# ScalarE makes four of sixteen products with C, on states turned by TensorE

## What was changed

ScalarE takes the products of n = 1, 5, 9, 13, GpSimd those of n = 2, 6, 10, 14, VectorE the other eight. For a unit of ScalarE, TensorE transposes the states into the two C banks one unit after the scan (`turn`), so that time lies on the partitions and C is one value per partition; ScalarE multiplies each bank back into the ring slot by a column of C (`scale=`), the first bank two units after the scan and the second three; TensorE then adds the slot up with an identity matmul, without a transpose. TensorE makes the columns of C once per sequence (`columns_c`). The sums of the units of ScalarE and GpSimd come four units after the scan, not two, so the order of the sums is a list of its own. Of ScalarE's pieces below, `times_c(q, j)` is its product, `turn` is TensorE's transpose, and the branch on ON_ACT is in `acc`. Two of the gate's logits and some of ScalarE's other work move by one step.

```diff
+LAG_LONG = 4
-POOL_C = (2, 5, 8, 11, 14)
+POOL_C = (2, 6, 10, 14)
+ACT_C = (1, 5, 9, 13)
...
+        C_USES = []
+        for q in UNIT:
+            if q not in NTH_POOL and q not in ON_ACT:
+                C_USES.append(q)
+            if q in LOGITS_AT:
+                C_USES.append(("LG", LOGITS_AT[q]))
+            if q - 1 in ON_ACT:
+                C_USES += [("T", q - 1, 0), ("T", q - 1, 1)]
...
+        def sum_step(q):
+
+            last_step_of_half = (q // UPH + 1) * UPH + 1
+            return min(q + (LAG_LONG if q in NTH_POOL or q in ON_ACT else LAG), last_step_of_half)
...
+            def times_c(q, j):
+                b, h, n = UNIT[q]
...
+                states = ring[:, q % RING, :].rearrange("p (e t d) -> p t e d", e=2, t=LB)
+                c = ("T", q, j)
+                act.wait_ge(C_full, C_USE[c] + 1)
+                for i in range(2):
+                    t = 2 * j + i
+                    last = a_.activation(states[:, t, :, :], c_bank(c)[:, i * 2 * P:(i + 1) * 2 * P].rearrange("p (e d) -> p e d", e=2),
+                                         ACT.Identity, scale=CT[:, b % 2, t, n:n + 1])
+                last.then_inc(hc_act, 1)
...
                     exp_dA(b * UPB + s)
-                    if s == 2:
+                    if b * UPB + s - 2 in ON_ACT:
+                        times_c(b * UPB + s - 2, 0)
+                    if b * UPB + s - 3 in ON_ACT:
+                        times_c(b * UPB + s - 3, 1)
+                    if s == 0 and not rest:
+                        columns_c(0)
+                    if s == 1:
                         soft(b, 1)
...
-                    if s == 6 and rest:
+                    if s == 7 and rest:
                         zs_T(b, (0, 1))
...
+            def turn(q):
+
+                pe.wait_ge(scan_done, 2 * q + 2)
+                for j in range(2):
+                    c = ("T", q, j)
+                    if C_USE[c] > 1:
+                        pe.wait_ge(*c_free(c))
+                    for i in range(2):
+                        for e in range(2):
+                            at = e * L + (2 * j + i) * P
+                            last = t_.transpose(c_bank(c)[:, (2 * i + e) * P:(2 * i + e + 1) * P], ring[:, q % RING, at:at + P], ident[:, :])
+                    last.then_inc(C_full, 1)
...
+                if q in ON_ACT:
+                    rows = ring[:, q % RING, :].rearrange("p (e t d) -> p t e d", e=2, t=LB)
+                    for j in range(2):
+                        pe.wait_ge(hc_act, NTH_ACT["T", q, j] + 1)
+                        last = t_.matmul(yT[:, 2 * j:2 * j + 2, :].rearrange("p t (e d) -> p t e d", e=2), ident[:, :], rows[:, 2 * j:2 * j + 2, :, :],
+                                         start=False, stop=False, skip_group_check=True)
+                    last.then_inc(acc_done, 1)
+                    return
...
-                    if q >= LAG:
-                        acc(q - LAG)
+                    if q - 1 in ON_ACT:
+                        turn(q - 1)
+                    for p in SUMS:
+                        if sum_step(p) == q:
+                            acc(p)
```

More of the change, by code:

```diff
@@ L77, in mamba_block @@
         bc_rows = sb("bc_rows", [C_HI + DS, L])
+        CT = sb("CT", [P, 2, LB, DS])
         xdbl = sb("xdbl", [XR, 2, L], f32r)
@@ L96, in mamba_block @@
         ident_ok, diag_ok = sem("ident_ok"), sem("diag_ok")
+        hc_act = sem("hc_act")
         exp_done, dbu_done, scan_done, C_full, hc_dve, hc_pool, acc_done = (sem(n) for n in
@@ L121, in mamba_block @@
         USES = ["W0", "W1", "T0.0", "T1.0", "X0.0", "X1.0", "XPT", "DTT"]
-        USES += [f"{n}.0" for n in ("XP", "DT0", "DT1", "DT2", "DT3")]
+        USES += [f"{n}.0" for n in ("XP", "DT0", "DT1", "DT2", "DT3", "CT")]
         for b in range(NB):
@@ L130, in mamba_block @@
             USES += [f"{n}.{b - 1}" for n in ("G0", "G1") if rest]
-            USES += [f"{n}.{b + 1}" for n in ("XP", "DT0", "DT1", "DT2", "DT3") if nxt]
+            USES += [f"{n}.{b + 1}" for n in ("XP", "CT", "DT0", "DT1", "DT2", "DT3") if nxt]
             USES += [f"{n}.{b - 1}" for n in ("G2", "G3") if rest]
@@ L188, in mamba_block, with c_bank, c_free @@
         ON_POOL = [q for q in UNIT if UNIT[q][2] in POOL_C]
-        ON_DVE = [q for q in UNIT if UNIT[q][2] not in POOL_C]
+        ON_ACT = [q for q in UNIT if UNIT[q][2] in ACT_C]
         NTH_POOL = {q: j for j, q in enumerate(ON_POOL)}
[L193 to L196, removed]
+        LOGITS_AT = {2 * UPB + 3: 0, 3 * UPB + 3: 1, 3 * UPB + 24: 2}
+        C_USES = []
[6 more added lines that the diff above has]
+                C_USES += [("T", q - 1, 0), ("T", q - 1, 1)]
+        C_USE = {c: j for j, c in enumerate(C_USES)}
+        BY_ACT = [c for c in C_USES if isinstance(c, tuple) and c[0] == "T"]
+        BY_DVE = [c for c in C_USES if c not in BY_ACT]
+        NTH_ACT = {c: j for j, c in enumerate(BY_ACT)}
+        NTH_DVE = {c: j for j, c in enumerate(BY_DVE)}
+        def c_bank(c):
+            return Cb[C_USE[c] % 2]
+        def c_free(c):
+            last = C_USES[C_USE[c] - 2]
+            return (hc_act, NTH_ACT[last] + 1) if last in NTH_ACT else (hc_dve, NTH_DVE[last] + 1)
+        def sum_step(q):
+            last_step_of_half = (q // UPH + 1) * UPH + 1
+            return min(q + (LAG_LONG if q in NTH_POOL or q in ON_ACT else LAG), last_step_of_half)
+        SUMS = sorted(UNIT, key=lambda q: (sum_step(q), q))
+        NTH_SUM = {q: j for j, q in enumerate(SUMS)}
         block = ctx.enter_context(nc.Block())
@@ L301, in times_b @@
                 if q >= RING:
-                    pool.wait_ge(acc_done, q - RING + 1)
+                    pool.wait_ge(acc_done, NTH_SUM[q - RING] + 1)
                 B = bB[:, p % 4, n % 2:n % 2 + 1, :].to_broadcast([P, 2, L])
@@ L405, in ctx_T, with columns_c @@
                     copy_use(ctxT[:, i, :], f"T{i}.{b}", lambda t: t[:, :])
+            def columns_c(b):
+                copy_use(CT[:, b % 2, :, :].rearrange("p t n -> p (t n)"), f"CT.{b}", lambda t: t[:, 0:LB * DS])
+            def times_c(q, j):
+                b, h, n = UNIT[q]
+                if n == ACT_C[0] and h == 0 and j == 0:
+                    k = USE[f"CT.{b}"]
+                    act.wait_ge(freed[k % 2], nth(k))
+                states = ring[:, q % RING, :].rearrange("p (e t d) -> p t e d", e=2, t=LB)
[6 more added lines that the diff above has]
+                last.then_inc(hc_act, 1)
             def tap(b, eb):
@@ L516, in gate_T @@
                 if b > 0:
-                    act.wait_ge(C_full, NTH_DVE["LG", b - 1] + 1)
+                    act.wait_ge(C_full, C_USE["LG", b - 1] + 1)
                 copy_use(gT[:, i, :], f"G{i}.{b}", lambda t: t[:, :])
@@ L599, in _ @@
                         x_dbl(b + 1)
+                    if s == 23 and nxt:
+                        columns_c(b + 1)
                     if s == 24 and nxt:
@@ L613, in _ @@
                         gate_T(b - 1, 3)
+            times_c(NU - 3, 1)
             xln(NB - 1)
@@ L631, in times_c @@
                 dve.wait_ge(scan_done, 2 * q + 2)
-                dve.wait_ge(C_full, NTH_DVE[q] + 1)
+                dve.wait_ge(C_full, C_USE[q] + 1)
                 states = ring[:, q % RING, :].rearrange("p (e l) -> p e l", e=2)
-                v_.tensor_tensor(states, Cb[NTH_DVE[q] % 2][:, :].unsqueeze(1).to_broadcast([P, 2, L]), states, ALU.mult).then_inc(hc_dve, 1)
+                v_.tensor_tensor(states, c_bank(q)[:, :].unsqueeze(1).to_broadcast([P, 2, L]), states, ALU.mult).then_inc(hc_dve, 1)
             def conv(b, ebs):
@@ L663, in logit_copy @@
             def logit_copy(b):
-                j = NTH_DVE["LG", b]
-                dve.wait_ge(C_full, j + 1)
-                v_.tensor_copy(logits[:, b * LB:(b + 1) * LB, :].rearrange("p t e -> p (t e)"), Cb[j % 2][:, 0:LB * 8]).then_inc(hc_dve, 1)
+                dve.wait_ge(C_full, C_USE["LG", b] + 1)
+                v_.tensor_copy(logits[:, b * LB:(b + 1) * LB, :].rearrange("p t e -> p (t e)"), c_bank(("LG", b))[:, 0:LB * 8]).then_inc(hc_dve, 1)
             def stats_2(b):
@@ L753, in _ @@
                 if i == 1:
-                    dve.wait_ge(C_full, NTH_DVE["LG", b - 1] + 1)
+                    dve.wait_ge(C_full, C_USE["LG", b - 1] + 1)
                 dve.wait_ge(filled[k % 2], nth(k))
@@ L775, in fill_c, with columns_c @@
                     pe.wait_ge(freed[k % 2], nth(k))
-                if NTH_DVE[q] > 1:
-                    pe.wait_ge(hc_dve, NTH_DVE[q] - 1)
+                if C_USE[q] > 1:
+                    pe.wait_ge(*c_free(q))
                 rows = C_LO + DS
-                t_.matmul(Cb[NTH_DVE[q] % 2][:, :], pick[:, n:n + 1].to_broadcast([rows, P]), xdbl[0:rows, b % 2, :], start=True, stop=True).then_inc(C_full, 1)
+                t_.matmul(c_bank(q)[:, :], pick[:, n:n + 1].to_broadcast([rows, P]), xdbl[0:rows, b % 2, :], start=True, stop=True).then_inc(C_full, 1)
+            def columns_c(b):
```

(23 more changed lines are left out.)

## The program it belongs to

```python
def step(state, xs):                       # for each of 512 time steps
    d_t, B_t, C_t, u_t = xs
    dA = jnp.exp(d_t[..., None] * A)       # 512 channels x 16 states
    state = state * dA + (d_t * u_t)[..., None] * B_t[:, None, :]
    y_t = jnp.einsum('ben,bn->be', state, C_t)
    return (state, y_t)
...
y = (y + D[None, :, None] * u) * jax.nn.silu(z)
x = x + y                                  # then layernorm, gate, experts
```

## The kernel as it stood

| | |
|---|---|
| time, median of 3 runs | 1254.54 us (1253.78 to 1257.11) |
| profiled execution: time, span | 1259.13 us, 1257.4 us |
| granted TensorE clock, mean | 0.867 |
| busy, whole span | TensorE 1026.1, VectorE 757.3, ScalarE 504.4, GpSimd 638.4 us |
| busy, from 60 to 520 us (460 us) | TensorE 291.2, VectorE 432.9, ScalarE 272.3, GpSimd 436.7 us |

### Its profile

How to read it: one execution, slowest core, us unless ns; L and a number is a source line. 1 busy time by engine, 2 the same in 40 slices (tenths; PEclk the granted TensorE clock), 3 DMA queues, 4 the chain that set the end, 5 groups by cost and what they waited for, 6 DMA issues and landing times.

```text
span 1257.4 us, 19123 instructions
## 1 busy us (share of the span) xinstructions
PE 1026.1 (82%) x4840; PEld 829.8 (66%) x4840; DVE 757.3 (60%) x830; ACT 504.4 (40%) x677; POOL 638.4 (51%) x469
## 2 busy tenths in 40 slices
PE   6364766576756747558999999999999999999996
PEld 3253554456445636456888888888888888888885
DVE  3889999899989998766243253432432434315321
ACT  4657555665566554223132232321321323214210
POOL 0599999999989999433122122321321223213211
PEclk8667778767766767758999999999999999999999
DMA  7453436524452444076234243521531534215211
GB/s 197 137 154 90 123 100 147 172 90 118 117 170 83 137 127 138 1 269 212 66 114 142 71 173 116 181 98 42 183 109 33 175 110 175 108 42 183 100 36 40
DMA packets 72164, 153.44 MB, mean 122 GB/s; under 512 B 10638, under 2 KB 16782, under 8 KB 72128
## 3 DMA queue, kind: packets, MB, share of 16 engines
q1 hardware_dynamic: 55840, 116.21, 27.1%
q0 software_dynamic: 13968, 36.45, 10.7%
q10 hardware_dynamic: 2320, 0.36, 0.3%
HBM read 314.73 MB, written 18.35 MB: 265 GB/s over the span
## 4 chain that ended last, share of the span: by engine, by line
PE 54%; DVE 1%; DMA 1%; issue 1%; POOL 0%; ACT 0%; POOLq 0%; DVEq 0%; ACTq 0%
PE hp L1568 11%; PE hp L1570 11%; PE hp L1569 11%; PE yp L1570 5%; PE yp L1569 5%; PE yp L1568 5%; PE tp L1625 2%; PE xp L1562 1%; PE hp L1580 0%; PE hp L1553 0%; DMA work<-out_dram,acc_index 0%; PE hp L1584 0%; PE hp L1588 0%; DMA work<-xln_dram,index 0%; PE yp L1630 0%
## 5 line engine op out<-in xcount | busy, mean ns | idle before, releaser
L304 POOL TENSOR_TENSOR ring<-du,bB 128x1024 f32<-128x1024 f32 x128 | 309.7, 2506 | 44.2 <-DVE du L710 43.2
L628 DVE TENSOR_TENSOR_SCAN ring<-dA,ring 128x512 f32<-128x512 f32 x256 | 295.8, 1206 | 14.0 <-ACT dA L401 12.5
L799 PE MATMUL yT<-ident,ring 128*128 128x128 f32 x1024 | 180.5, 338 | 131.2 <-POOL ring L313 73.3
L799 PEld LDWEIGHTS yT<-ident,ring 128*128 128x128 f32 x1024 | 153.8, 176 | 162.1 <-POOL ring L313 82.3
L401 ACT ACTIVATE dA<-delta,Acol 128x512 f32<-128x512 f32 x256 | 175.4, 690 | 175.7 <-DVE ring L628 174.7
L1568 PE MATMUL hp<-w_hi,xT_hi 128*128 128x512 f32 x576 | 230.3, 400 | 0.9 <-issue 0.9
L1199 POOL DMA_INDIRECT out_dram<-work,out_index x37 | 37.4, 1010 | 379.1 <-DVE work L1482 372.5
L1570 PE MATMUL hp<-w_hi,xT_lo 128*128 128x512 f32 x576 | 227.5, 395 | 0.0
L1569 PE MATMUL hp<-w_lo,xT_hi 128*128 128x512 f32 x576 | 227.3, 395 | 0.0
L1496 DVE TENSOR_TENSOR work<-hp,work 128x512 f32<-128x512 f32 x74 | 51.1, 691 | 233.8 <-PE hp L1570 229.2
L1462 DVE TENSOR_TENSOR w_lo<-stage,w_hi 128x2048 fp32r<-128x2048 f32 x48 | 109.0, 2288 | 38.9 <-ACT w_hi L1244 38.8
(11 more groups left out here) (206 smaller groups left out, 1309.0 us busy)
## 6 DMA issues: line engine op xcount, KB each, us to landing
stage<-in_L_ffn_w_kernel_dram SPq DMA_DIRECT2D x156, 1024.0 KB
stage<-in_L_ffn_wo_kernel_dram SPq DMA_DIRECT2D x76, 1024.0 KB
bB<-bcs SPq DMA_DIRECT2D x64, 512.0 KB, 3.6
bC<-bcs SPq DMA_DIRECT2D x40, 256.0 KB, 4.3
xall<-in_x_dram SPq DMA_DIRECT2D x1, 4096.0 KB, 14.1
xln_dram<-xlnb SPq DMA_DIRECT2D x4, 1024.0 KB, 6.9
out_dram<-xall SPq DMA_DIRECT2D x4, 1024.0 KB, 9.0
xall<-g POOLq DMA_DIRECT2D x7, 512.0 KB, 5.5
```

The source lines that it names most:

```text
L304: g_.tensor_tensor(ring[:, q % RING, :].rearrange("p (e l) -> p e l", e=2), dub(b, h * 2 * L, 2 * L).rearrange("p (e l) -> p e l", e=2), B ...
L628: v_.tensor_tensor_scan(o, dA[r % SB][:, :], o, 0.0, ALU.mult, ALU.add).then_inc(scan_done, 1)
L799: last = t_.matmul(yT[:, t, e * P:(e + 1) * P], ring[:, q % RING, e * L + t * P:e * L + (t + 1) * P], ident[:, :], start=False, stop=(n == ...
```

## Expected

VectorE and GpSimd, both nearly full in the scan stage, bound the kernel, GpSimd's relief being what counts: 20 less 5 less 3 gives 12 us, 1254.5 to 1242 us, range 1227 to 1258.

## Timing with the edit

The edit hardly moved the run time (-0.47%).

The changed kernel takes 1252.38 us (median of 18 runs, 1248.96 to 1253.89) against 1256.9 us before, measured beside it (1253.78 to 1264.45): the ratio is 0.9953, with a 95% interval of 0.9941 to 0.9964. It is faster by about 0.5%: 4.5 us between the medians, some 6 us by the ratio.

A forecast was written before the change was run, and what follows sets the result against it.

The forecast's parts named there:

- 20 us of relief: Scan stage: GpSimd gives up 8 of 40 products with C at 2.545 us, 20.4 us, the size to count on.
- 5 us for late exponentials: ScalarE, scan stage: a bank of pieces between exponentials holds the next scan up some 0.2 us, 32 times.
- 3 us for TensorE's longer queue: Scan stage: a turn comes late behind an input projection and ScalarE stands still ahead of an exponential; 3 us.
- a few us of idle time between the two engines: Scan stage: a few us of GpSimd's 20 us remain idle where VectorE and GpSimd wait for each other.
- 0.45 us: ScalarE: estimated time of one piece of 256 columns; 58 us for all 128, or 0.9 us a bank.
- 169.9 us waiting for scans: ScalarE's waits for scans in the profile before, from which the prediction said it has the time for its pieces.
- TensorE's queue fell behind at the low clock: Rival, scan stage: every turned unit holds ScalarE and scan 0.9 us more, 29 us, making 1268 us; slower 0.15.
- 80 us that were summed up: TensorE: turning 32 units and summing them untransposed, less 24 fills, adds about 80 us to 291 us.
- four records of 0.733 us: TensorE: price of a turned unit's untransposed sum, instead of one pass of 1.41 us.

The follow-up runs named there:

- TensorE's part alone: Changed kernel with its turns and identity sums, without ScalarE's pieces and the waits on them: stage 455.85 us, ratio 0.9866 to the kernel before.
- ScalarE's part alone: Changed kernel with ScalarE's 128 pieces reading the ring in place, without turns, fills free of ScalarE: stage 460.01 us, ratio 0.9938 to the kernel before.

## Review

### Why the prediction was right in kind and wrong in size

The forecast was 12 us less (1254.5 to 1242 us): 20 us of relief, less 5 us for late exponentials, less 3 us for TensorE's longer queue. The kernel became faster, but by about 6 us by the ratio, and by 4.2 us in the scan stage, from the first scan to the start of the last unit's. The kinds were right: a gain capped by GpSimd, less what late exponentials and TensorE's queue take back. All three sizes were too favourable, and the way in which exponentials become late was another than the one reckoned with.

**Main cause of the small gain.** VectorE gives up 29.1 us of products. With these products simply left out and nothing in their place, the stage fell from 469.8 to 453.5 us; the work that replaces them on ScalarE and TensorE puts it back up to 465.6 us. So 16.2 us are won and 12.0 us given back. Of the 12.0 us, ScalarE's pieces (its products, of 128x256) put back alone cost 6.5 us, TensorE's turns (its transposes of the states) and sums put back alone 2.3 us, and their waits for each other the remaining 3.2 us. The last two figures are smaller than the spread between executions of one kernel (5 us).

- **The relief, taken as the 20 us of products that GpSimd gives up.** Right in kind, 4 us too much: GpSimd gave up 21.3 us (101.8 to 80.5) and 16.2 us came out. The forecast itself named a few us of idle time between the two engines, and then put them at nothing in its sum. With the products left out, VectorE's idle time in the stage rose by 6.3 us (27.1 to 33.4), 5.0 us of it in waits for TensorE's sums, and its softplus passes took 21.2 us and not 18.0; why they ran longer is not shown. That GpSimd is the cap was shown by leaving out half of its remaining products with C as well: the stage fell by another 12.5 us, to 441.0 us, 9.0 us of it idle time of VectorE, and about VectorE's whole relief came out. In the changed kernel GpSimd is still busy 49.54 of 50 us between 300 and 350 us, as before.
- **Late exponentials, reckoned as some 0.2 us at each of 32 places, about 5 us.** ScalarE's pieces cost 6.5 us when put in alone, and the scans' waits for exponentials went from 13.3 to 25.5 us. The length of a piece was well estimated (0.45 us against 467 ns measured). What failed was the even 0.2 us: of the 22 waits of the changed kernel only six are of that kind, 1.4 us together, and three such stood before. The cost lies where ScalarE has work of its own in the same step. Around four silu passes with their table loads ScalarE had hardly a gap before, and its exponential was just in time; with four pieces added there it came 1.53 us late. Beside the softplus it was 0.88 us, beside copies out of two PSUM banks 0.91 us; each of these came three times. That ScalarE idled 169.9 us waiting for scans said nothing of these places.
- **TensorE's turns late behind an input projection, 3 us.** TensorE's part alone cost 2.3 us, but the coupling of the two queues another 3.2 us, so 5.5 in all; with the turned units' sums cut short 5.2 us came back. The dearest case was not a projection but the gate's logits: 6.97 us of small matmuls ahead of a turn, for which ScalarE waited 6.42 us, and the scan 4.69 us. A projection did hold a turn up too: ScalarE waited 2.31 us for it, and VectorE's convolution 2.35 us.
- **Slower was held possible if TensorE's queue fell behind at the low clock.** It did not: VectorE's waits for rows of C fell from 11.9 to 7.2 us. The mean granted clock of the stage rose from 0.73 to 0.82, and TensorE's busy time rose from 295 to 337 us and not by the 80 us that were summed up. Part of that sum was a misreading: it priced a turned unit's sum as four records of 0.733 us, 2.93 us, though such records overlap (48 of them were busy 27.9 us, 0.58 us each); the sum took 2.44 us.

The three misses, 3.8 + 1.5 + 2.5 = 7.8 us, are the difference between 12 and 4.2 us. The range of 1227 to 1258 us held the time.

What stays open: how the GpSimd cap and the added path divide in the changed kernel itself, since the parts were measured with GpSimd's load as changed, and only the kernel with the products left out was run with less of it. The split of the 12.0 us rests on one trace of each kernel; that ScalarE's pieces are the largest share is borne out by whole times (median 1241.67 us with TensorE's work alone, 1249.57 with ScalarE's alone, 1252.38 with both).

### What to carry to other kernels

An engine that makes operands just ahead of a consumer, through two buffers, has little room even where it idles a third of the time: look at each step of its queue into which new work falls, above all those where it has no gap already, and price them one by one rather than by the total of its idle time. When two engines are full side by side, the relief of one is worth no more than that of the other. Work that passes through two in-order queues and back (turn, scale, sum) also costs what each queue holds ahead of it, which no sum of busy times shows.

### What the runs showed of the hardware

An activation of few columns costs far more than its share of columns: 128x2 took 256 ns where 128x256 took 467 ns, so cutting 99% of the columns took away less than half of the time. The Trainium skill, "ScalarE: Activation LUTs", section "What ACT_TABLE_LOAD costs", gives about 280 ns plus 0.833 ns a column for an activation with a pointer operand; that is an estimate of 493 ns for 256 columns and 282 ns for 2. The trace agrees in the slope and lies 26 ns below it in both.

TensorE's mean granted clock over the stage was 0.81 or 0.82 in the kernels with the identity sums of 512 columns (the changed one, the one with pieces of 2 columns, the one with TensorE's part alone) and 0.73 to 0.76 in those without them (0.73 before, 0.75 with these sums cut short, 0.76 with the products left out and with ScalarE's part alone). Where it was higher, the transposes of the other units' sums (24 of 32 in each sequence when changed) were shorter: 338 ns before, 328 to 334 ns at 0.75 and 0.76, 313 ns at 0.81 and 293 to 302 ns at 0.82. These 768 matmuls took some 35 us less in the changed kernel than at the old length, which is part of why TensorE's busy time rose by 42 us only. That the clock shortened them is argued from this agreement; no run changed the clock alone.

VectorE's softplus passes, each the same 128x1024, did not take the same time: in the kernel before 1.2 us for the first two and 2.06 to 3.38 us for the other six. What makes them longer is not shown.
